# A fused attention and mixture-of-experts layer: 320 slots an expert in place of 336, and the down projection in whole fp32

**Trace summary.** One profiled execution on the slowest core, in us unless ns is written; L12 is line 12 of the kernel. 1 busy time (PEld: TensorE's weight loads), 2 busy tenths in 40 slices (PEclk: granted clock), 3 DMA queues, 4 the chain that ended last, 5 costly groups with the idle time before them and its releaser, 6 DMA issues.

```text
span 680.5 us, 13581 instructions
## 1 busy us (share of the span) xinstructions
PE 466.1 (68%) x3705; PEld 427.4 (63%) x3705; DVE 481.2 (71%) x1230; ACT 383.8 (56%) x1159; POOL 354.2 (52%) x338
## 2 busy tenths in 40 slices
PE   2285938778989898740798898979899798720000
PEld 1285837667868777530798888879889798610000
DVE  5354645848888786764587788868787778508998
ACT  2274845737878788610686777768678587500000
POOL 6410000027754736477777777777777777750000
PEclk9768887959899898975699999999899899955555
DMA  8999999998798976354898898979889788439882
GB/s 283 228 343 272 331 285 325 322 256 252 205 213 214 188 185 188 102 209 159 276 321 277 260 284 274 283 242 297 264 280 296 245 277 262 148 93 388 296 288 99
DMA packets 74561, 170.25 MB, mean 250 GB/s; under 512 B 12841, under 2 KB 38876, under 8 KB 72480
## 3 DMA queue, kind: packets, MB, share of 16 engines
q1 hardware_dynamic: 57072, 129.97, 64.6%
q0 software_dynamic: 17456, 39.89, 17.5%
HBM read 89.00 MB, written 86.17 MB: 257 GB/s over the span
## 4 chain that ended last, share of the span: by engine, by line
DMA 23%; DVE 18%; issue 10%; POOL 6%; PE 5%; ACT 2%; POOLq 1%; DVEq 0%; SPq 0%; ACTq 0%
DMA pairs<-osb,tok 21%; DVE pair_sum L1184 8%; POOL pairs L430 5%; ACT pr L782 1%; POOL routed L421 1%; DVE osb L1159 1%; PE bank L510 1%; PE bank L664 1%; DVE xlo L1124 1%; DVE wlo L1129 1%; DMA routed<-rows,slots 1%; DVE xb L1188 1%; DMA xall<-pairs 1%; DVE hT L1143 1%; DMA xt<-routed 1%
## 5 line engine op out<-in xcount | busy, mean ns | idle before, releaser
L430 POOL DMA_INDIRECT pairs<-osb,tok x192 | 206.3, 1075 | 58.6 <-issue 54.6
L421 POOL DMA_INDIRECT routed<-rows,slots x128 | 126.1, 985 | 179.1 <-DMA routed<-pad_rows 111.6
L782 ACT ACTIVATE pr<-bank,nm 128x256 f32<-128x256 f32 (+1 forms) x256 | 104.1, 420 | 75.3 <-DVE nm L991 74.8
L517 PE MATMUL bank<-k_stack,q_stack 128*128 128x256 f32 (+1 forms) x256 | 74.2, 365 | 57.3 <-DMA k_stack<-parts 34.3
L517 PEld LDWEIGHTS bank<-k_stack,q_stack 128*128 128x128 f32 x256 | 55.7, 221 | 65.7 <-issue 32.6
L664 PE MATMUL bank<-xhi,whi 128*128 128x336 f32 x256 | 89.0, 348 | 0.0
L664 PE MATMUL bank<-xhi,wlo 128*128 128x336 f32 x256 | 83.6, 326 | 0.0
L664 PE MATMUL bank<-xlo,whi 128*128 128x336 f32 x256 | 83.3, 325 | 0.0
L991 DVE TENSOR_REDUCE nm<-bank 128x2 f32<-128x512 f32 x64 | 44.1, 689 | 54.7 <-PE bank L519 54.1
L674 PE MATMUL bank<-cst,xt 112*128 112x112 f32 x384 | 50.6, 270 | 45.4 <-DVE xlo L1124 23.0
L674 PEld LDWEIGHTS bank<-cst,xt 112*128 112x128 f32 x384 | 41.1, 146 | 51.3 <-DVE xlo L1124 25.1
(11 more groups left out here) (163 smaller groups left out, 1233.4 us busy)
## 6 DMA issues: line engine op xcount, KB each, us to landing
routed<-pad_rows SPq DMA_DIRECT2D x64, 462.0 KB, 9.9
xt<-routed SPq DMA_DIRECT2D x64, 462.0 KB, 4.3
wexp<-experts_dram SPq DMA_DIRECT2D x65, 384.0 KB, 4.7
xall<-pairs SPq DMA_DIRECT2D x8, 1024.0 KB, 5.9
rows<-pairs SPq DMA_DIRECT2D x8, 1024.0 KB, 5.7
q_stack<-parts SPq DMA_DIRECT2D x48, 128.0 KB
k_stack<-parts SPq DMA_DIRECT2D x48, 128.0 KB
parts<-q_parts SPq DMA_DIRECT2D x8, 512.0 KB, 4.7
```

The costliest lines, as they stand in the source:

```text
L421: pool.indirect_dma_start(out=routed, out_offset=bass.IndirectOffsetOnAxis(ap=slots[:, t, k:k + 1], axis=0), in_=rows[:, t, :], in_offset= ...
L430: pool.indirect_dma_start(out=pairs, out_offset=bass.IndirectOffsetOnAxis(ap=tok[k][0:PT, j:j + 1], axis=0), in_=osb[k][0:PT, j, :], in_of ...
L517: pe.matmul(dst[:, h * n:(h + 1) * n], qs[:, 2 * s + h, queries], ks[:, 2 * s + h, 0:n], start=True, stop=False)
L782: last = act.activation(dst[s % 2][:, h, :], src[:, h * n:(h + 1) * n], ACT.Exp, bias=nm[:, s % 2, maxima + h:maxima + h + 1], scale=1.0, ...
```

**Old kernel.**

| What | Number |
| --- | --- |
| median of 3 runs (lowest to highest) | 678.11 us (675.26 to 683.25) |
| profiled execution, its own time | 682.31 us |
| its span; granted TensorE clock, mean | 680.5 us; 0.846 of full |
| busy over the span: PE, DVE, ACT, POOL | 466.1, 481.2, 383.8, 354.2 us |
| busy in 420 to 480 us: PE, DVE, ACT, POOL | 52.73, 45.26, 42.73, 46.88 us |
| in 420 to 480 us: granted clock, share of DMA, rate | 0.97, 0.86, 272 GB/s |
| in 600 to 620 us: PE busy, granted clock | 1.72 us, 0.50 |

**Computes.**

```python
x = L0_attn_x
x = x + attn(layernorm(x), wq, bq, wk, bk, wv, bv, wo, bo)
x = x + ffn(layernorm(x), gate_w, w13, w2)

def ffn(x, gate_w, w13, w2):                    # 2048 tokens
    probs = softmax(x @ gate_w.T)               # 64 experts
    topk_w, topk_idx = top_k(probs, 8)
    combine = (one_hot(topk_idx, 64) * topk_w[..., None]).sum(axis=1)
    for e in range(64):                         # a scan
        h = silu(x @ w13[e][:128].T) * (x @ w13[e][128:].T)
        out += combine[:, e, None] * (h @ w2[e].T)
    return out
```

**Patch.** An expert gets 320 slots: two tiles of 128 rows and one of 64. The half tiles of two neighbours share one tile of places, weights and outputs (`tok_two`, `wgt_two`, `osb_two`), in its lower and upper 64 partitions, and GpSimd sends that tile after the second of them. The down projection takes `hT` and `w2` whole in fp32: three matmuls for nine, no split of `hT` and of the down weights. The gate and up weights (`w13`) and the down weights (`w2`) have buffers and loads of their own, and so have the counts of the overflow table (`gt`). `CAP`, the number of slots, also sets from which token on an expert overflows.

```diff
-PT = 112
-CAP = CAPT * PT
+HALF_P = P // 2
+CAP = 2 * P + HALF_P
+FILL_P, FILL_T = 80, 4
+def half(k):
+    return slice((k % 2) * HALF_P, (k % 2 + 1) * HALF_P)
...
# SyncE: padding, rows and weights
-    sp.dma_start(routed[bass.ds(e * REG, CAP), :].rearrange("(p t) d -> p (t d)", p=PT),
-                 pad_rows[0:PT, :, :].rearrange("p t d -> p (t d)")).then_inc(prefill_done, 16)
+    sp.dma_start(routed[bass.ds(e * REG, CAP), :].rearrange("(p t) d -> p (t d)", p=FILL_P),
+                 pad_rows[0:FILL_P, :, :].rearrange("p t d -> p (t d)")).then_inc(prefill_done, 16)
...
-    sp.dma_start(xt[k][0:PT, :, :].rearrange("p t d -> p (t d)"),
-                 routed[bass.ds(row, CAP), :].rearrange("(p t) d -> p (t d)", p=PT)).then_inc(xt_in[k], 16)
+    sp.dma_start(xt[k][:, 0:2, :].rearrange("p t d -> p (t d)"),
+                 routed[bass.ds(row, 2 * P), :].rearrange("(p t) d -> p (t d)", p=P)).then_inc(xt_in[k], 16)
+    sp.dma_start(xt[k][half(k), 2, :], routed[bass.ds(row + 2 * P, HALF_P), :]).then_inc(xt_in[k], 16)
...
     sp.wait_ge(wl_ready, used)
-    sp.dma_start(wexp[k][:, :], experts...).then_inc(w_in[k], 16)
+    sp.dma_start(w13[k][:, :], weights[:, 0:W13]).then_inc(w13_in[k], 16)
     sp.wait_ge(tw_ready, used)
     rows_in(k, row)
+    sp.wait_ge(ob_ps, used)
+    sp.dma_start(w2[k][:, :], weights[:, W13:WW]).then_inc(w2_in[k], 16)
...
# GpSimd: send(q, k)
-    for j in range(CAPT):
+    for j in range(2):
         pool.indirect_dma_start(out=pairs, ... tok[k] ..., in_=osb[k][:, j, :], ...).then_inc(sent[k], 16)
+    if k % 2 == 1:
+        pool.wait_ge(ob_out, q * 4 + k + 1)
+        pool.indirect_dma_start(out=pairs, ... tok_two[k // 2] ..., in_=osb_two[k // 2][:, :], ...)\
+            .then_inc(sent_two[k // 2], 16)
...
# TensorE: down projection of the expert before
-    for j in range(CAPT):
-        dst = ps_oa[kk % 2][0:PT, j * D:(j + 1) * D] if j < 2 else ps_ob[kk % 2][0:PT, 0:D]
-        o = split_product(dst, ..., (whi[kk], wlo[kk]), (hhi[kk % 2], hlo[kk % 2]), 1, swap=True)
+    pe.wait_ge(w2_in[kk], (bq + 1) * 16)
+    for j in range(2):
+        o = pe.matmul(ps_oa[kk % 2][:, j * D:(j + 1) * D], hT[kk % 2][:, j * P:(j + 1) * P], w2[kk][:, :],
+                      start=True, stop=True)
+    o.then_inc(oa_ps, 1)
+    pe.matmul(ps_ob[kk % 2][half(kk), 0:D], hT[kk % 2][:, 2 * P:CAP], w2[kk][:, :],
+              start=True, stop=True).then_inc(ob_ps, 1)
...
# ScalarE: no rounding of hT, weights without the down part
-    act.copy(whi[k][:, :], wexp[k][:, :]).then_inc(wh_ready, 1)
+    act.copy(whi[k][:, :], w13[k][:, :]).then_inc(wh_ready, 1)
-    act.copy(hhi[k % 2][:, :], hT[k % 2][:, :]).then_inc(hh_ready, 1)
...
# VectorE: no rest of hT, places and weights in four copies
-    dve.tensor_tensor(hlo[k % 2][:, :], hT[k % 2][:, :], hhi[k % 2][:, :].bitcast(fp32), ALU.subtract).then_inc(hl_ready, 1)
     if n >= 4:
         dve.wait_ge(sent[k], earlier_sends(q))
+        if k % 2 == 0:
+            dve.wait_ge(sent_two[k // 2], q * 16)
-    dve.tensor_copy(tok[k][0:PT, :], ...)
-    dve.tensor_copy(wgt[k][0:PT, :], ...).then_inc(tw_ready, 1)
+    dve.tensor_copy(tok[k][:, :], places ...)
+    dve.tensor_copy(tok_two[k // 2][half(k), :], rest_places ...)
+    dve.tensor_copy(wgt[k][:, :], ...)
+    dve.tensor_copy(wgt_two[k // 2][half(k), :], ...).then_inc(tw_ready, 1)
```

More of the change, by code:

```diff
@@ L24 @@
 SKIP = 0x6000
-WW = DC * 2 * INTER + D
+W13 = DC * 2 * INTER
+WW = W13 + D
 EPS = 1e-5
@@ L83, in program @@
         bos = sb("bos", [P, D])
-        pad_rows = sb("pad_rows", [P, CAPT, RW])
+        pad_rows = sb("pad_rows", [P, FILL_T, RW])
         xall = sb("xall", [P, NT, D])
@@ L127, in program @@
         xT = sb("xT", [P, DC, P])
-        tok = [sb(f"tok{i}", [P, CAPT], i32) for i in range(4)]
-        wgt = [sb(f"wgt{i}", [P, CAPT]) for i in range(4)]
+        tok = [sb(f"tok{i}", [P, 2], i32) for i in range(4)]
+        wgt = [sb(f"wgt{i}", [P, 2]) for i in range(4)]
+        tok_two, wgt_two = [sb(f"tok_two{i}", [P, 1], i32) for i in range(2)], [sb(f"wgt_two{i}", [P, 1]) for i in range(2)]
         with ExitStack() as early:
@@ L146, in program @@
                                      for n in ("wq", "wk", "wv")]
-            gt = qkp[1][:, :, :].bitcast(fp32).rearrange("p v c -> p (v c)")[:, 0:NE * OVT].rearrange("p (e o) -> p e o", o=OVT)
             xnT = [esb(f"xnT_{v}", [P, DC, SEQ], fp32r) for v in ("hi", "lo")]
@@ L154, in program @@
             pt = [[esb(f"pt{h}_{i}", [P, 3 * P]) for i in range(PAIRS)] for h in range(2)]
-        whi = [sb(f"whi{i}", [P, WW], fp32r) for i in range(4)]
-        wexp = [sb(f"wexp{i}", [P, WW]) for i in range(4)]
+            gt = esb("gt", [P, NE, OVT])
+        whi = [sb(f"whi{i}", [P, W13], fp32r) for i in range(4)]
+        w13 = [sb(f"w13_{i}", [P, W13]) for i in range(4)]
+        w2 = [sb(f"w2_{i}", [P, D]) for i in range(4)]
         xt = [sb(f"xt{i}", [P, CAPT, RW]) for i in range(4)]
-        wlo = [sb(f"wlo{i}", [P, WW], fp32r) for i in range(4)]
+        wlo = [sb(f"wlo{i}", [P, W13], fp32r) for i in range(4)]
         xhi, xlo = ([sb(f"x{n}{i}", [P, DC, CAP], fp32r) for i in range(2)] for n in ("hi", "lo"))
-        hhi, hlo = ([sb(f"h{n}{i}", [P, CAP], fp32r) for i in range(2)] for n in ("hi", "lo"))
         sg = [sb(f"sg{i}", [P, CAP]) for i in range(2)]
         hT = [sb(f"hT{i}", [P, CAP]) for i in range(2)]
-        osb = [sb(f"osb{i}", [P, CAPT, D]) for i in range(4)]
+        osb = [sb(f"osb{i}", [P, 2, D]) for i in range(4)]
+        osb_two = [sb(f"osb_two{i}", [P, D]) for i in range(2)]
         psum_k = [sb(f"pair_sum{i}", [P, D]) for i in range(2)]
@@ L197, in program @@
         cnt_ps, ov_link, ov_ready, ov_stored = sem("cnt_ps"), sem("ov_link"), sem("ov_ready"), sem("ov_stored")
-        w_in = [sem(f"w_in{i}") for i in range(4)]
+        w13_in, w2_in = ([sem(f"{n}_in{i}") for i in range(4)] for n in ("w13", "w2"))
         xt_in = [sem(f"xt_in{i}") for i in range(4)]
@@ L202, in program @@
         xh_ready, xl_ready = ([sem(f"x{n}{c}_ready") for c in range(DC)] for n in "hl")
-        wh_ready, wl_ready, hh_ready, hl_ready = sem("wh_ready"), sem("wl_ready"), sem("hh_ready"), sem("hl_ready")
+        wh_ready, wl_ready = sem("wh_ready"), sem("wl_ready")
         g_ps, u_ps, sg_ready, h_ready = sem("g_ps"), sem("u_ps"), sem("sg_ready"), sem("h_ready")
         oa_ps, ob_ps, oa_out, ob_out = sem("oa_ps"), sem("ob_ps"), sem("oa_out"), sem("ob_out")
-        sent, tw_ready = [sem(f"sent{i}") for i in range(4)], sem("tw_ready")
+        sent, sent_two = [sem(f"sent{i}") for i in range(4)], [sem(f"sent_two{i}") for i in range(2)]
+        tw_ready = sem("tw_ready")
         v_pad, v_ld, v_tx, v_xT, v_gu, v_sg, v_h = (sem("v_" + n) for n in ("pad", "ld", "tx", "xT", "gu", "sg", "h"))
@@ L253, in earlier_sends @@
         def earlier_sends(q):
-            return q * (16 * CAPT)
+            return q * (16 * 2)
+        def half(k):
+            return slice((k % 2) * HALF_P, (k % 2 + 1) * HALF_P)
         def unit(b, s):
@@ L324, in _ @@
             for e in range(4):
-                sp.dma_start(wexp[e][:, :], experts[e]).then_inc(w_in[e], 16)
+                sp.dma_start(w13[e][:, :], experts[e, :, 0:W13]).then_inc(w13_in[e], 16)
+                sp.dma_start(w2[e][:, :], experts[e, :, W13:WW]).then_inc(w2_in[e], 16)
             def rows_in(k, row):
-                sp.dma_start(xt[k][0:PT, :, :].rearrange("p t d -> p (t d)"),
-                             routed[bass.ds(row, CAP), :].rearrange("(p t) d -> p (t d)", p=PT)).then_inc(xt_in[k], 16)
+                sp.dma_start(xt[k][:, 0:2, :].rearrange("p t d -> p (t d)"),
+                             routed[bass.ds(row, 2 * P), :].rearrange("(p t) d -> p (t d)", p=P)).then_inc(xt_in[k], 16)
+                sp.dma_start(xt[k][half(k), 2, :], routed[bass.ds(row + 2 * P, HALF_P), :]).then_inc(xt_in[k], 16)
             for e in range(4):
@@ L344, in load @@
                 sp.wait_ge(wl_ready, used)
-                sp.dma_start(wexp[k][:, :], experts.rearrange("e p w -> (e p) w")[bass.ds(wrow, P), :])\
-                    .then_inc(w_in[k], 16)
+                weights = experts.rearrange("e p w -> (e p) w")[bass.ds(wrow, P), :]
+                sp.dma_start(w13[k][:, :], weights[:, 0:W13]).then_inc(w13_in[k], 16)
                 if isinstance(q, int) and q == 1:
@@ L361, in _ @@
             sp.wait_ge(wl_ready, NE - 3)
+            sp.wait_ge(ob_ps, NE - 3)
             with sp.If(total > 0):
@@ L367, in _ @@
                     sp.dma_start(routed[bass.ds(pad, P), :], pad_rows[:, 0, :]).then_inc(v_pad, 16)
-                    sp.dma_start(wexp[0][:, :], experts[bass.ds(e, 1)].rearrange("e p w -> (e p) w")).then_inc(v_ld, 16)
+                    weights = experts[bass.ds(e, 1)].rearrange("e p w -> (e p) w")
+                    sp.dma_start(w13[0][:, :], weights[:, 0:W13]).then_inc(v_ld, 16)
+                    sp.dma_start(w2[0][:, :], weights[:, W13:WW]).then_inc(v_ld, 16)
```

(76 more changed lines are left out.)

**Forecast.** GpSimd was taken to set the pace (4.12 us an expert), TensorE close behind; about 9 us from the loop, 1 us from prefill, about 3 us lost at the end: -7 us, 671 us, 8 in 10 between 658 and 697.

**Effect.** The edit cost 6.4% of the run time.

The changed kernel takes 721.0 us (720.54 to 725.13, 4 runs), the kernel before 677.79 us in the same comparison (675.26 to 683.25, 4 runs). The ratio is 1.064, with a 95% interval of 1.0564 to 1.0715: 43 us slower. The profiled spans are 718.4 and 680.5 us.

The account below looks back on a forecast made before the run.

Parts of the forecast that it names:

- TensorE's sum: Expert stage: TensorE goes from 3.6 to about 3.9 to 4.0 us an expert, some covered by its 0.46 us stalls.
- The prefill: Filling of the experts' slots with padding rows: being smaller, it may add 1 us of gain.
- Whole fp32: Down projection: 0.26 us a record at full clock and 256 columns, up to 1.55 us for three matmuls, against 1.04 split.
- GpSimd: Expert stage: scatters fall from 4.12 to 3.45 us an expert, so GpSimd falls out of first place.
- The overflow: End of the experts: one overflow tile, no longer hidden behind queued scatters, is exposed and loses about 3 of 10 us.
- the fear that more experts overflow: 16 fewer slots: one or two more overflow, some 15 us each, about 686 or 701 us; slower by over 1%: 0.35.

**Why the prediction was wrong.**

It forecast 671 us, faster by 7 us; the kernel took 721.0 us, slower by 43 us.

- **The main cause: the half tiles slow TensorE down.** The prediction took GpSimd's 4.12 us an expert as the pace and TensorE as next; it priced the down projection, gate and up, and left the transposes as they were, so that TensorE would take 3.9 to 4.0 us an expert. TensorE takes 4.54 us, at a granted clock of 1.00, and is what sets the pace. Two transposes of 128 rows and one of 64, for each half of the features, take 1.14 us where six of 112 rows took 0.51 us: in the trace each load of 64 rows comes after 0.17 us of idle time, and at each change between 128 and 64 rows the weights load together with their own matmul and no longer ahead of it. With the same kernel but all six transposes on 128 rows, the expert fell to 4.01 us and the time by 30.8 us to 690.17 us. The failed step is thus a term left out of TensorE's sum: the transposes were put at no change, and they cost 0.63 us more an expert. The Trainium skill has a rule that fits, in TensorEngine Tiling (Array Packing), section Key Properties: "Changing tiling mode (not just tile) drains the TensorE". If tiles of 64 rows or columns run in another mode, each 64-row transpose and the 64-column down matmul would drain the engine on the way in and on the way out; the direction agrees for both (1.14 against 0.63 us; 1.54 against 1.43 us with 128 columns), but no trace shows the mode itself.
- **The prefill: wrong in sign.** The filling of the experts' slots with padding rows was put down as 1 us gained, for 440 KB instead of 462 KB a fill. The fills went out more slowly from 80 partitions than from 112: between 20 and 140 us the core moved 257 GB/s instead of 294, with the DMA engines as busy (0.98 and 1.01); the last fill went out at 156.8 instead of 140.3 us, TensorE's wait for the attention's loaded keys rose from 34.3 to 47.9 us, and the first transpose of an expert's rows came 14.9 us late. With only the fills put back to 112 partitions the kernel took 706.17 us. With their pieces halved, still from 80 partitions, it took 722.86 us, no less than the changed kernel. The Trainium skill's page SBUF — State Buffer, in Door 1: The DMA port swizzle, says that DMA bandwidth depends on how many of 16 ports the partitions reach; by its table partitions 0 to 79 reach 12 ports and 0 to 111 all of them, and the fullest port has 8 partitions either way, so that its load grows from 8 x 4224 to 8 x 5632 bytes (an estimate). The core's lower rate agrees in direction; that the port is the cause no run here shows.
- **Whole fp32: right in size, to the hundredth by luck.** Up to 1.55 us was forecast for three whole matmuls, from records at half clock; 1.54 us was measured, but 0.11 us of it belong to the narrow third matmul: three on 128 columns took 1.43 us. It did not decide the outcome: with the transposes on 128 rows, the third down matmul on 128 columns and the split put back, the kernel was no faster (688.33 us) than with whole fp32 in the same place (685.33 us), because GpSimd then set the pace again (busy or between two scatters in 191.9 of 200 us).
- **GpSimd: right.** It was named as what set the pace before, and as falling out of first place; of 210 us among the experts it now waits 48.2 us for outputs.
- **The overflow: right that it would be exposed, wrong in sign.** Of the fear that more experts overflow nothing came: one tile ran in both. The tile was to take back 3 us of the gain once no queued scatters hide it. It does stand alone now, but the time from TensorE's last regular matmul to the first load of the sums fell from 16.4 to 12.8 us.

With the fills from 112 partitions and all transposes on 128 rows in one kernel it took 673.77 us, 0.992 of the kernel before (0.9865 to 0.9976), and 47.2 us less than the changed kernel. So the two terms that the forecast had wrong are nearly all of the miss of 50 us. That 673.77 us lies near the forecast of 671 is partly luck: in that kernel the end takes about 13 us for 16.4 where it had been put down as longer, and TensorE's 4.01 us an expert hold 0.12 us of larger transposes and 0.11 us of the narrow down matmul that nobody had priced.

**What to carry to other kernels.**

A smaller tile was not cheaper by its rows here (1.14 us for 0.51): when one tile of 64 rows or columns stands between tiles of 128, count the switches, not the columns, and read in the timeline whether the weight loads still run ahead. When a constant such as a capacity also sets the shape of a transfer elsewhere, price that transfer anew: fewer bytes from fewer partitions moved more slowly here (257 for 294 GB/s in the core), in a stage that the change was not about. And where an engine is followed closely by a second one (4.12 us for GpSimd, 3.49 us for TensorE's own path), relieving the first is worth only what the second does not take.

**What was not expected of the hardware.**

- The delay of a narrow matmul shows ahead of it: from the start of the wide down matmuls' four records to the start of the third matmul it is 0.96 us when that one has 64 columns, and 0.86 us when it has 128.
- With 80 partitions for 112, SyncE's own issue of a fill went from a median of 317 to 855 ns, and the rate of the whole core fell by an eighth (294 to 257 GB/s), though the DMA engines' busy share hardly moved (0.98 and 1.01): here that share did not show the loss. The median fill landed 6.5 us after its issue, and 9.8 us before the change.
- With the nine split matmuls of the down projection put back (the half tiles' transposes and third down matmul at 128), TensorE was busy 55.53 in place of 57.98 of 60 us, and the time stayed where it was, with VectorE at 54.55 us and the DMA engines at 0.97, and with scatters of 1156 ns on GpSimd in place of 989: the engine that sets the pace changed, and the pace hardly did.
